# Both halves of tiles 0 to 13's transposes evicted by VectorE

**Profile.** The page is one execution under the profiler, slowest core; times in us unless marked ns, Lnnn a source line. Parts: engine busy times, 40 slices in busy tenths (PEclk is TensorE's granted clock), DMA queues, the critical chain, the costliest instruction groups (busy, mean ns, idle before and its releaser), DMA issues.

```text
span 634.8 us, 18721 instructions; the slowest of 8 cores (629.7 to 634.8 us)
## 1 busy us (share of the span) xinstructions
PE 574.6 (91%) x6571; PEld 334.5 (53%) x6656; DVE 367.3 (58%) x798; ACT 530.8 (84%) x602; POOL 29.8 (5%) x50
## 2 busy tenths in 40 slices
PE   1879999999999999999999999899998899889983
PEld 0446555666555556665557645455555555455541
DVE  0535555555688887224573365865477544677666
ACT  0334899999999999999977789999998999798964
POOL 5000100000000000000000000010001000000100
PEclk9989999999999999999999999999998999899998
DMA  7999910110341111002300000034004120243506
GB/s 126 177 209 341 239 40 5 33 35 20 67 84 36 35 35 19 3 3 34 52 2 1 2 2 2 2 69 102 35 36 100 37 67 35 68 92 78 134 35 199
DMA packets 12617, 42.67 MB, mean 67 GB/s; under 512 B 1776, under 2 KB 1904, under 8 KB 11632
## 3 DMA queue, kind: packets, MB, share of 16 engines
q0 software_dynamic: 6480, 27.27, 21.8%
q1 hardware_dynamic: 6048, 14.20, 6.4%
HBM read 43.56 MB, written 8.39 MB: 82 GB/s over the span
## 4 chain that ended last, share of the span: by engine, by line
PE 52%; ACT 23%; issue 9%; DVE 8%; DMA 6%; another core or an unknown queue 1%; DVEq 1%; POOL 1%; ACTq 1%; POOLq 0%; SPq 0%
ACT PT L621 22%; PE ps_sc L540 13%; PE ps_pv L569 12%; PE ps_j L494 10%; PE ps_j L504 9%; PE ps_j L523 5%; DMA wq<-wqg 3%; PE ps_sc L552 2%; DMA tab_s<-tab 2%; DVE on_s L749 1%; PE ps_j L514 1%; DMA xr<-bfrep 1%; DVE bn L786 1%; DVE bn L787 1%
## 5 line engine op out<-in xcount | busy, mean ns | idle before, releaser
L621 ACT ACTIVATE PT<-ps_sc 128x1024 bf16<-128x1024 f32 x512 | 500.9, 1024 | 58.4 <-PE ps_sc L540 40.9
L569 PEld LDWEIGHTS ps_pv<-va,PT 128*128 128x128 bf16 x4096 | 187.2, 98 | 77.7 <-issue 11.8
L569 PE MATMUL ps_pv<-va,PT 128*128 128x65 bf16 x4096 | 204.7, 194 | 8.5 <-DVE on_s L749 3.4
L540 PE MATMUL ps_sc<-qT,kT 64*128 64x512 bf16 x896 | 175.4, 388 | 7.5 <-ACT PT L621 3.5
L494 PE MATMUL ps_j<-xT,wk 128*128 128x512 bf16 x227 | 69.6, 397 | 17.9 <-DMA xT<-xTc 14.5
L504 PE MATMUL ps_j<-wv,xT 128*128 128x256 bf16 x512 | 74.8, 275 | 1.0 <-DMA wv<-wvg 0.8
L494 PE MATMUL ps_j<-xT,wq 128*128 128x512 bf16 x228 | 72.2, 388 | 2.5 <-issue 1.3
L523 PE MATMUL ps_j<-wfq,yqT 128*128 128x512 bf16 x212 | 63.1, 387 | 6.8 <-issue 4.9
L540 PEld LDWEIGHTS ps_sc<-qT,kT 64*128 64x128 bf16 x896 | 44.1, 93 | 39.3 <-issue 17.7
L691 DVE TENSOR_TENSOR va<-ps_j,bv_s 128x512 bf16<-128x512 f32 x32 | 22.1, 693 | 60.4 <-PE ps_j L504 42.5
L504 PEld LDWEIGHTS ps_j<-wv,xT 128*128 128x128 bf16 x512 | 41.3, 98 | 28.9 <-issue 25.3
(11 more groups left out here) (66 smaller groups left out, 320.5 us busy)
## 6 DMA issues: line engine op xcount, KB each, us to landing
xr<-x POOLq DMA_DIRECT2D x4, 2048.0 KB, 55.0
xr<-bfrep POOLq DMA_DIRECT2D x16, 512.0 KB, 5.3
out<-zf SPq DMA_DIRECT2D x15, 512.0 KB, 3.0
wst<-wfh SPq DMA_DIRECT2D x16, 256.0 KB, 2.6
xT<-xTc POOLq DMA_DIRECT2D x3, 1024.0 KB, 31.6
wk<-wkg POOLq DMA_DIRECT2D x8, 256.0 KB, 5.4
wq<-wqg POOLq DMA_DIRECT2D x8, 256.0 KB, 10.6
wv<-wvg POOLq DMA_DIRECT2D x4, 512.0 KB, 9.9
```

The costliest lines, as they stand in the source:

```text
L540: i = e.matmul(ps_sc[:, n % 2, half * 512:(half + 1) * 512], kT[r0:r0 + 64, g % 2, hp, kt * 128:(kt + 1) * 128], qT[r0:r0 + 64, q_block(2 ...
L569: i = e.matmul(ps_pv[:, half, t * 65:t * 65 + 65], PT[:, n % 4, half * 512 + t * 128:half * 512 + (t + 1) * 128], va[:, g % 2, kt, h * 65: ...
L621: e.activation(PT[:, n % 4, :], ps_sc[:, n % 2, :], AF.Exp, bias=SHIFT, scale=0.125).then_inc(exp_done, 1)
```

**Old kernel.**

| what | value |
|---|---|
| time, median of 3 runs | 637.67 us (636.63 to 638.22) |
| the profiled execution, its own time | 636.38 us |
| its span, slowest core (all: 629.7 to 634.8) | 634.8 us |
| TensorE busy | 574.6 us (91%) |
| ScalarE busy | 530.8 us (84%), of it 500.9 in 512 exponentials |
| VectorE busy | 367.3 us (58%) |
| chain that ended last | PE 52%, ACT 23%, issue 9%, DVE 8%, DMA 6% |

**Computes.**

```python
q, k, v = x @ wq.T + bq, x @ wk.T + bk, x @ wv.T + bv      # q and k get a rotary embedding
a = softmax(q @ k.T / sqrt(64)) @ v                         # for each of the 16 heads
y = layernorm(x + a)
# the second product in fp8 values: both sides clipped and rounded to e4m3
out = layernorm(y + fp8(y) @ fp8(wf).T + bf)
```

**Modification.**

`on_act(j)` says which engine evicts a job. Before, the second half of every transpose was ScalarE's. Now it is ScalarE's only for tiles 14 and 15 (after the last step); those of tiles 0 to 13 are VectorE's, at the same step. The job order, the banks and the steps stay. The counters that the waits use follow from `on_act`.

```diff
 def on_act(j):
     kind = JOBS[j][0]
-    return (j < FIRST and kind in "KQ") or (kind == "T" and JOBS[j][2] == 1)
+    return (j < FIRST and kind in "KQ") or (kind == "T" and JOBS[j][1] >= TAIL and JOBS[j][2] == 1)
```

**Predicted.** From about 410 to 608 us TensorE and ScalarE were taken to limit in turns; 3.4 us saved less 0.7 us for delayed normalizations gave 2.7 us, so 635.0 us from 637.67, range 632.2 to 638.0 us.

**After the run.** New time over old: 1.0046, so close to no change.

The changed kernel takes 639.32 us (median of 10 runs, 638.48 to 640.77), the kernel before 636.64 us (10 runs, 634.41 to 638.22). The ratio is 1.0046, 95% interval 1.0033 to 1.0059: 2.7 us slower. The forecast was 2.7 us faster than the three runs of the page before (637.67 us), 635.0 us, range 632.2 to 638.0 us. The kernel before took 636.49 us (median of 29) in the session of the first four experiments.

What follows compares the result with a forecast made beforehand.

Steps and rivals of the forecast that it cites:

- The saving: Fourteen copies leave ScalarE as light steps end: ten pay 0.3 us and four 0.1 us on the path, 3.4 us.
- TensorE's 4.8 us of recorded waits for exponentials: TensorE's waits of 2.7 + 2.1 us for ScalarE's exponentials before the change, said to fit the 3.4 us.
- The cost: About two new VectorE casts stand close ahead of a block's normalization and delay value products: 0.7 us taken off.
- The rival: Set in the experiments: ScalarE's relief lets TensorE run denser, so the granted clock falls; no chance was given.
- The sentence for the other side: VectorE's queue late at layer norms and rotary: five or six casts cost 0.6 to 0.8 us each, 639.5 us; slower 0.10.

Runs made afterwards that it cites:

- the first four experiments: Changed kernel: tile 8, or tiles 0, 4, 8, back on ScalarE, or dummy copies added; kernel before: tile 8 moved; ratios 1.0018, 1.0002, 1.0051, 1.0034.

**Why the prediction was wrong.**

**The main cause.** VectorE evicts in the order of its program, and one of the fourteen new casts came late: that of the second half of tile 8's transpose, ready at 558.2 us, stood behind a block normalization and 1.5 us of layer-norm statistics and started at 560.8 us. F(8,0), the first half of tile 8's product, needs this half and its PSUM bank and started 1.3 us late; TensorE stood idle ahead of it for 1.5 us where it had been 0.05, and the eight steps of the pipeline around it (464 to 472) took 10.53 us in place of 9.23. Moving this single cast in the kernel before made it 2.2 us slower (638.51 us, ratio 1.0034, 1.0018 to 1.0049); putting it alone back on ScalarE in the changed kernel took the ratio from 1.0046 to 1.0018; and leaving it on VectorE but ahead of the statistics took it to 1.0006 (0.9995 to 1.0016), no difference from before that is clear of noise.

**The saving was not there.** The prediction let each copy taken from ScalarE pay 0.1 to 0.3 us, 3.4 us in all, since copy plus exponential take 1.4 us and TensorE's step 1.1 us. This term failed: it was put at 3.4 us and measured about 0.3. It looked at one step, where the next three count. Around tile 6's second half (medians of 8 cores) three steps took 1.38 + 0.90 + 0.92 = 3.20 us with the copy on ScalarE and 0.90 + 1.19 + 1.10 = 3.19 us without: TensorE is up to two scores ahead and goes on with F during the copy, and ScalarE then catches up at 0.90 us a step against TensorE's 1.10. The copy filled time in which ScalarE would wait for scores. Giving ScalarE fourteen dummy copies of the same length on top of the changed kernel put the time at 640.20 us, ratio 1.0051 (1.0033 to 1.0070), against 1.0046 without: over the steps where the clock does not decide they cost about 0.3 us net. With 3.4 us on the path the ratio would have been about 1.010, outside that interval. That TensorE's 4.8 us of recorded waits for exponentials "fit" the saving was no support; they came to 5.1 us after the change.

**The cost was looked for on the wrong side.** The prediction charged 0.7 us for casts that stand ahead of a normalization and delay it. The costly case is the reverse: a cast that stands behind one. What had to be asked of each of the fourteen was who waits for this eviction, and how soon; for most, the job that follows in the bank comes three or four steps later and the product that reads the half later still. For tiles 0, 4 and 8 the two halves of the transpose come one right after the other, and the next job in the second half's bank, two or three steps later, is the product that reads it. Putting these three back on ScalarE, with eleven casts left on VectorE, gave 636.95 us, ratio 1.0002 (0.9988 to 1.0017). Steps 332 to 360, where tile 0's lies, went from 31.60 to 30.88 us; tile 0's and tile 4's were not tried apart from each other, and that this kernel is faster than the one with tile 8's half alone put back (1.0018, 1.0005 to 1.0031) is not clear of noise in the times.

**The clock was not in the sum.** The mean granted clock over all cores was 0.9880 in the changed kernel (10 executions) and 0.9909 in the kernel before (27 executions). On the slowest core, which sets the time, it was 0.9857 and 0.9874; with its mean span of 637.8 and 635.0 us, (1 - clock) x span makes 9.1 and 8.0 us lost. Over the changed kernel's executions a core's span grew by 0.95 us for each us so lost, so I estimate 1.0 us of the 2.7 from the clock. This is rough, since a fall behind the last exponential counts in it and costs no time. The profiled executions fit it: the stretches whose medians the clock hardly moves sum to 1.8 us, and the two in which it falls on some cores (steps 398 to 412 and 456 to 464) add 0.7 and 0.3 us. A part of the clock's share is the late cast's own doing: with this cast alone moved, the clock over all cores fell to 0.9892, and on 3 of 8 cores it dropped in the very steps of the stall, so that they took 12.1 us and not 10.5. The rival, that relieving ScalarE makes TensorE denser and so lowers the clock, has no support: with the dummy copies, which give ScalarE its load back, the clock was lowest, 0.9869. With tile 8's half alone put back it was 0.9893, still below the 0.9909 before, and with those of tiles 0, 4 and 8 put back and eleven copies still gone 0.9904, so most of what the clock lost came with three casts and not with the fourteen copies.

**The sentence for the other side** had the right mechanism, VectorE late where its work bunches, and 639.5 us, close to the measured 639.32. That closeness is luck: it started from 637.67 us, the median of three runs, where ten gave 636.64, so it stood for 1.8 us slower and 2.7 were measured; and six casts at 0.8 us less the 3.4 us of saving would be 1.4 us at most. It took five or six casts at 0.6 to 0.8 us each; the runs show one at 1.3 us and its effect on the clock, less at tiles 0 and 4, and next to no saving to set against them. I gave it a chance of 0.10 only, because VectorE was 58% busy on the mean, and a mean does not show that 2.6 us of its work stand between a full bank and its eviction.

**Left open.** F(8,0) starts 0.5 us after tile 8's cast ends, and on most cores before the cast that follows it ends, so it does not wait for that one; why not sooner was not tried. The 0.25 us more of steps 360 to 398 and the 0.27 us of 472 to 486 were not traced to one cast each, and two other falls of the clock were not isolated: near 485 us, on 4 cores before and 7 after in the profiled executions, and near 410 us, on none and 4. The second goes with tile 0's cast, which is made at about that time: the clock fell there on 13 of 32 cores in the four kernels that have this cast on VectorE and on 2 of 24 in the three that have it on ScalarE. No run changed this cast alone.

**What to carry to other kernels.**

Before an eviction moves to another engine, look up two things for every single instance: the first instruction that waits for this buffer, and what stands ahead of the eviction in the new engine's program at that point. One late instance can cost more than the others save, and moving its place in the queue may mend it for nothing. An engine near 90% busy isn't thereby the limit: with two score tiles of slack between ScalarE and TensorE, a 0.5 us copy was made up for within three steps, which a dummy copy of the same length shows directly.

**What was not expected of the hardware.**

A stall of TensorE of 1.3 to 1.5 us cost, on some cores, more than itself. In the three kernels that have it (the changed one, the one before with tile 8's half alone moved, and the changed one with dummy copies), the granted clock fell in the same eight steps on 3 or 4 of 8 cores, and these steps took 12.0 to 12.1 us in place of 10.5; in the four kernels without it, no core's clock fell there. On 13 of the other 14 cores with the stall it fell near 618 us instead, behind the last exponential, where the fall costs no time; without the stall it did so on 3 of 32. Elsewhere a single fall lengthens steps 398 to 412 from 14.9 to 16.2 us, so one costs 1.3 us there, and 1.5 us in the steps of the stall. These are one profiled execution of each kernel; why the fall comes at once on some cores and 60 us later on others is not shown.
